# A GNN layer on one core: a fourth picked tile in every fourth half, and node transposes ahead of the first layer 1

## The chip, the cores and the metric

The kernel runs on one core of a Trainium2 chip. The metric is the device time of one execution in microseconds (us), as the median of several runs. The engines are TensorE (PE), VectorE (DVE), ScalarE (ACT), GpSimd (POOL) and SyncE (SP, here only a DMA queue).

## What is computed

A graph has 3125 nodes of 96 features and 103125 edges sorted by destination, with 17 attributes each.

```python
h = jnp.maximum(_layernorm(x, axis=-1), 0.0)
hid = jax.nn.relu(edge_attr @ W1.T + b1)          # layer 1, 17 -> 96
w = hid @ W2.T + b2                               # layer 2, 96 -> 96
msg = w * h[src]
agg = jax.ops.segment_sum(msg, dst, num_segments=3125)
out = x + jax.nn.relu(h @ Ws.T + bs + agg @ Wn.T + bn)
```

## The kernel before

**Tiles.** 128 edges are a tile, 4 tiles a block, 4 blocks a half (16 tiles), 2 halves a unit. There are 806 tiles, 202 blocks, 25 whole units and 2 blocks over. Every engine's program walks over blocks in turns, `turn(u, s)` with s from 0 to 7 in unit u; k is the half in the unit and q the block in the half. Some programs (SP, ACT, DVE) are loops over pairs of units, PE's is a loop over single units, POOL's over single units first and then over pairs.

**A turn.** PE does layer 1 of the next block (L669, one matmul of 512 columns), layer 2 of the block before (L685), and the scatter of the block before that (L697), in 8 slots; in each slot stand two or three pick matmuls. ACT applies the relu (L526), DVE multiplies layer 2's result by the rows of h (message, L904), makes the one-hot of the destinations (L919) and adds the scattered sums (L932). ACT and DVE also split the attributes into high, middle and low bf16 parts (`attr_hi`, `attr_mid`, `attr_r`, `attr_lo`), which SP transposes by DMA into `stackT` (L365), a half at a time, for layer 1.

**The rows of h.** Of the 16 tiles of a half, POOL gathers most by an indirect DMA per tile (L450) from `h_rows` in memory, which the kernel itself stores first. In the first half the first 12 tiles are gathered from x instead and normalized in place (`raw_statistics` on DVE, `raw_normalize` on ACT). The last 3 tiles of each half (not of the first) are picked by PE: DVE compares the source numbers with each of 25 node columns (`picks`, L879, 25 operations per half for all 3 tiles), and 25 matmuls per tile (L714) with the bf16 parts of h as the moving side add up the rows in one of two PSUM banks `ps_g`; DVE reduces the three parts into the gathered tile (`evacuate`, L912). `peg_bank` gives the tile's bank and `peg_reuse` how many tiles back the bank was last used, so that PE waits for that reduction. With 6 picked tiles per unit the banks alternate. In 11 halves one more tile, row tile 12, comes by 128 small DMAs issued on SP and ACT (L285) and one copy (L356).

**SP's order.** `load_half` loads the source numbers of a half (`srcb` for picks, `idx` for gathers, the latter after the gathers of the half before the last have landed), then `transpose` follows for the same half.

**The start.** x is loaded and normalized by DVE and ACT and stored to `h_rows`; then SP reloads x in another order for the end result (L381, L382), and only then issues the first transpose. PE transposes h into `hT` (25 transposes, 4 per PSUM bank, `node_task`, L640; ACT copies each bank, `node_evacuate`, L541): two tasks ahead of the first layer 1, the others in the turns of the first half. The middle and low parts of h for picks are made on ACT (L579) and DVE (L1032, L1048).

**The end of a unit.** Each unit also finishes 125 nodes (`final`, `chunk`, `finish`), in the fifth to seventh turns, which makes one turn of PE per unit about 0.44 us longer.

Of the kernel before, what the change touches and what calls it, by code (L numbers as in the profile page):

```python
# [19 lines left out]
PEG = (3, 3)  # L20
# [3 lines left out]
UPEG = sum(PEG)  # L24
PMAX = max(PEG)
# [12 lines left out]
RAW_BLOCKS = 3  # L38
# [7 lines left out]
assert AGGW >= N + WIN and KS <= P and 0 < REST <= HALF and TILES - UNITS * UNIT * BLOCK <= HTILES - PMAX  # L46
PICKS = PMAX * TILE
# [6 lines left out]
ROW_J = HTILES - PMAX - 1  # L54
ROW_TILES = [(2 * u + 1) * HTILES + ROW_J for u in range(3, UNITS, PAIR)]
ROW_GROUPS = len(ROW_TILES)
assert UNITS % PAIR == 1 and ROW_GROUPS == UNITS // PAIR - 1 and max(b for _, b in ROW_TURNS.values()) == TILE and HTILES - PMAX - ROW_J == 1


def peg_before(u, k):  # L60

    return UPEG * u + (0 if k else -PEG[0])


def peg_slices(k):

    work = [(j, c) for j in range(PEG[k]) for c in range(NC)]
    return [work[q * len(work) // HALF:(q + 1) * len(work) // HALF] for q in range(HALF)]


def peg_slot(k, q, slot):

    part = peg_slices(k)[q]
    return part[slot * len(part) // SLOTS:(slot + 1) * len(part) // SLOTS]
# [7 lines left out]
def peg_ends(k, q):  # L82

    return [j for j, c in peg_slices(k)[q] if c == NC - 1]


def peg_bank(k, j):
    return (j + k * PEG[0]) % BANKS


def peg_reuse(k, j):

    order = [peg_bank(a, b) for a in range(2) for b in range(PEG[a])] * 2
    at = UPEG + j + k * PEG[0]
    return next(d for d in range(1, at) if order[at - d] == order[at])


def gnn_layer(nc, x, src, src_rows, row_src, dst, attr, attr_rows, w1, w1_part, b1, w2, ws, wn, out):
# [10 lines left out]
    with ExitStack() as ctx:  # L109
# [28 lines left out]
        hT_v = hT[0:D, :].rearrange("d (p c) -> d c p", c=NC)  # L138
# [31 lines left out]
        srcb = [sb(f"srcb{k}", [NP, PICKS], i32) for k in range(2)]  # L170
        srcx = [sb(f"srcx{k}", [NP, PICKS], fp16) for k in range(2)]
        pick = [sb(f"pick{k}", [NP, NC, PMAX, PICK_ROW], bf16) for k in range(2)]
# [63 lines left out]
        def known(i):  # L236
            return isinstance(i, int)

# [5 lines left out]
        def landed(u, s):  # L244

            if known(u) and u < 0:
                return 0
            k, q = s // HALF, s % HALF
            each = max(0, min(BLOCK, HTILES - PEG[k] - q * BLOCK))
            first = BLOCK if k == 0 else each  # L250
            if known(u) and u == UNITS:
# [7 lines left out]
        def last_slot(eng, at):  # L259

            v, a = at
            if a == 0 and not (known(v) and v == 0):
                eng.wait_ge(row_copied, 16 * v)
            else:
                eng.wait_ge(gathered[UNIT - 1], 16 * v + 16 * (2 + a))
# [30 lines left out]
        assert max(c for k in range(2) for j, c in peg_slices(k)[0]) < NC * (HALF - 1) // HALF  # L296
        NODE_TASKS = -(-NC // 4)
        assert 2 < NODE_TASKS <= 2 * HALF
# [14 lines left out]
        def _(sp):  # L313
# [11 lines left out]
            def load_half(u, k, at=None, parts=(None, None), first=None):  # L325
# [3 lines left out]
                if not (known(u) and h == 0):  # L329
                    last_tiles = src_rows[bass.ds(h * HTILES + HTILES - PMAX, PMAX), :]  # L330
                    sp.dma_start(srcb[k][:, :], last_tiles.rearrange("t e -> (t e)").unsqueeze(0)  # L331
                                 .broadcast_to([NP, PICKS])).then_inc(srcb_in[k], 16)
# [43 lines left out]
            for q, (c0, c1) in enumerate(CHUNKS):  # L376
# [58 lines left out]
        def _(pool):  # L435
# [6 lines left out]
            def gather(u, k, tiles, raw=0):  # L442
# [3 lines left out]
                for j in range(tiles):  # L446
                    if raw and j == raw:
                        pool.wait_ge(h_out, 32 * len(CHUNKS))
                        pool.nop(nofuse=True)
                    pool.indirect_dma_start(  # L450
                        g_sb[k][:, j, :], None, x[:, :] if j < raw else h_dram[:, :],
                        bass.IndirectOffsetOnAxis(ap=idx_sb[k][:, j:j + 1], axis=0)
                    ).then_inc(gathered[HALF * k + j // BLOCK], 16)
# [30 lines left out]
        def _(act):  # L484
            a = nc.scalar

            def attr_hi(u, k):
# [4 lines left out]

            act.wait_ge(eps_set, 2)
# [7 lines left out]
                         scale=1.0 / D).then_inc(std_done, 1)  # L501

# [13 lines left out]

            def attr_mid(u, k):
                act.wait_ge(ar_done, 2 * u + k + 1)
                a.copy(stack[k][:, :, 3 * ED:6 * ED].rearrange("p t (n f) -> p t n f", n=3),  # L519
                       nat_r[:, :, :].unsqueeze(2).broadcast_to([P, HTILES, 3, ED])).then_inc(amid_done, 1)  # L520
# [17 lines left out]
            def node_evacuate(i):  # L538
                act.wait_ge(node_ps, i + 1)
                n = min(4, NC - 4 * i)  # L540
                a.copy(hT_v[:, 4 * i:4 * i + n, :],  # L541
                       ps_g[i % 2][0:D, 0:n * NP].rearrange("p (c n) -> p c n", c=n)).then_inc(node_sb, 1)

            def turn(u, s, last=False, part=None):
# [6 lines left out]
                if early and 2 * s + 2 < NODE_TASKS:  # L551
                    node_evacuate(2 * s + 2)
# [602 lines left out]
```

## Time and profile before

| | us |
|---|---|
| median of 3 runs | 836.23 |
| lowest, highest | 834.1, 837.03 |
| the profiled execution | 837.05 |
| its span in the profile | 835.2 |
| PE busy | 783.3 |
| POOL busy | 619.8 |
| DVE busy | 648.8 |
| ACT busy | 235.4 |

The profile is of one execution. Busy times of PE are modelled from pipelined matmuls, so its pace is better read from the distances of the starts. "issue" as a releaser means that the engine waited for nothing that the profile shows, such as its own sequencer between two DMA issues. PE's granted clock is at its upper level throughout; only in the first part of the run, up to 47 us, PE's matmuls last about twice as long as later.

### The profile page before, as it was taken

Reading aid. Unit: us, or ns where it says so; the run is one execution under the profiler, and the core shown is the slowest. Engines: PE = TensorE matmul, PEld = TensorE weight load, DVE = VectorE, ACT = ScalarE, POOL = GpSimd, SP = SyncE. Lnnn points to the kernel's source line nnn. Section 1 sums busy time; section 2 is a strip of 40 time slices with the busy share of each in tenths; the row PEclk is TensorE's granted clock in tenths of the full one; section 3 lists DMA queues with packets and bytes.
Section 4 is the critical chain, followed back from the end, with each engine's and each line's share of the span. In section 5 each row is a group of like instructions: output and inputs, shape, how many; then the busy total and the mean of one; then the engine's idle time right before and its main releaser. Section 6 shows DMA issues by size and latency. Waiting matters only on the chain.

```text
span 835.2 us, 27595 instructions
## 1 busy us (share of the span) xinstructions
PE 783.3 (94%) x7240; PEld 712.1 (85%) x7240; DVE 648.8 (78%) x2306; ACT 235.4 (28%) x372; POOL 619.8 (74%) x657
## 2 busy tenths in 40 slices
PE   1499999999999899999999999899999999899997
PEld 0499999998998898998998888799898898898996
DVE  8679878778778687787787777678777778787884
ACT  8722223222223122222223222222122222222221
POOL 6767777777777777777777777777777777777774
PEclk9999999999999999999999999999999999999997
DMA  7835444545544644544644544464454454454451
GB/s 203 153 76 110 99 84 99 112 85 97 113 84 85 122 85 88 111 95 88 119 88 88 105 101 88 88 117 89 84 114 97 83 114 96 83 103 106 91 116 31
DMA packets 161241, 83.37 MB, mean 100 GB/s; under 512 B 136750, under 2 KB 149920, under 8 KB 161166
## 3 DMA queue, kind: packets, MB, share of 16 engines
q1 hardware_dynamic: 136228, 49.46, 28.2%
q0 software_dynamic: 20736, 31.89, 20.2%
q10 hardware_dynamic: 4202, 1.36, 0.7%
q14 instruction: 70, 0.57, 0.2%
q8 instruction: 5, 0.08, 0.0%
HBM read 52.97 MB, written 2.40 MB: 66 GB/s over the span
## 4 chain that ended last, share of the span: by engine, by line
POOL 27%; PE 26%; SPq 19%; issue 17%; DMA 9%; DVE 2%; DVEq 0%; POOLq 0%
POOL gathered L450 27%; PE ps_g L714 15%; SPq L285 10%; PE ps_l L685 6%; DMA stackT<-stack 5%; PE ps_ag L697 3%; DMA gathered<-h_rows,idx 3%; SPq L278 3%; SPq L365 3%; PE ps_l L669 2%; SPq L343 1%; SPq L331 1%; SPq L382 1%; DVE stats L811 0%; SPq L323 0%
## 5 line engine op out<-in xcount | busy, mean ns | idle before, releaser
L450 POOL DMA_INDIRECT gathered<-h_rows,idx x636 | 606.0, 953 | 201.0 <-issue 187.3
L714 PE MATMUL ps_g<-h_part,pick 125*128 125x288 bf16 x3675 | 673.8, 286 | 0.0
L714 PEld LDWEIGHTS ps_g<-h_part,pick 125*128 125x128 bf16 x3675 | 359.0, 116 | 14.8
L879 DVE TENSOR_SCALAR pick<-srcx 125x384 bf16<-125x384 f16 x1250 | 344.2, 343 | 6.0 <-issue 3.9
L685 PE MATMUL ps_l<-w_sb,relu 97*128 97x96 f32 x1616 | 292.3, 264 | 0.0
L685 PEld LDWEIGHTS ps_l<-w_sb,relu 97*128 97x128 f32 x1616 | 266.5, 193 | 21.6
L697 PEld LDWEIGHTS ps_ag<-hot,msg 128*96 128x96 f32 x1616 | 230.5, 165 | 23.3 <-DVE msg L904 1.9
L697 PE MATMUL ps_ag<-hot,msg 128*96 128x32 f32 x1616 | 225.3, 222 | 1.7 <-DVE msg L904 1.7
L526 ACT ACTIVATE relu<-ps_l 96x512 f32<-96x512 f32 x202 | 119.7, 593 | 370.9 <-PE ps_l L669 210.5
L904 DVE TENSOR_TENSOR msg<-ps_l,gathered 128x384 f32<-128x384 f32 x202 | 112.1, 555 | 101.7 <-PE ps_l L685 81.4
L669 PE MATMUL ps_l<-stackT,w_s 122*96 122x512 bf16 x202 | 79.3, 392 | 30.5 <-DMA stackT<-stack 30.3
L519 ACT CAST stack<-nat_r 128x816 bf16<-128x816 f32 x52 | 45.7, 878 | 210.3 <-DVE nat_r L852 205.8
L912 DVE TENSOR_REDUCE gathered<-ps_g 128x96 f32<-128x288 f32 x147 | 65.6, 446 | 19.9 <-issue 19.9
L919 DVE TENSOR_TENSOR hot<-local,iota_f 128x128 f32<-128x128 f32 x202 | 57.3, 284 | 7.0 <-DVE srcx L866 1.9
L669 PEld LDWEIGHTS ps_l<-stackT,w_s 122*96 122x96 bf16 x202 | 25.1, 124 | 41.1 <-issue 36.5
L490 ACT CAST stack<-nat 128x816 bf16<-128x816 f32 x52 | 45.2, 869 | 0.3 <-DMA nat<-attr_half 0.3
L986 DVE SCALAR_TENSOR_TENSOR fin_sb<-ps_l,x_sb 125x96 f32<-125x96 f32 x25 | 6.4, 257 | 38.6 <-PE ps_l L685 35.8
L932 DVE TENSOR_TENSOR aggT<-aggT,ps_ag 96x32 f32 x202 | 35.1, 174 | 1.7 <-PE ps_ag L697 1.4
L858 DVE TENSOR_TENSOR stack<-nat_r,stack 128x272 bf16<-128x272 f32 x52 | 22.5, 432 | 0.0
L852 DVE TENSOR_TENSOR nat_r<-nat,stack 128x272 f32<-128x272 f32 x52 | 22.2, 426 | 0.1
L866 DVE TENSOR_SCALAR srcx<-srcb,first 125x384 f16<-125x384 int32 x50 | 21.1, 422 | 0.0
L450 POOL DMA_INDIRECT gathered<-x_in,idx x12 | 12.1, 1006 | 4.4 <-issue 3.4
(83 smaller groups left out, 123.4 us busy)
## 6 DMA issues: line engine op xcount, KB each, us to landing
row_sb<-h_rows SPq DMA_DIRECT2D x880, 0.4 KB
gathered<-h_rows,idx POOLq DMA_INDIRECT x636
srcb<-src_rows SPq DMA_DIRECT2D x51, 187.5 KB
row_sb<-h_rows ACTq DMA_DIRECT2D x528, 0.4 KB
nat<-attr_half SPq DMA_DIRECT2D x53, 136.0 KB
out_rows<-fin_sb ACTq DMA_DIRECT2D x24, 46.9 KB
x_sb<-x_in SPq DMA_DIRECT2D x1, 1050.0 KB
idx<-src_half SPq DMA_DIRECT2D x52, 8.0 KB
```

The source lines that it names most:

```text
L285: eng.dma_start(row_sb[p:p + 1, :], h_dram[bass.ds(r, 1), :]).then_inc(rows_in, 16)
L450: pool.indirect_dma_start(g_sb[k][:, j, :], None, x[:, :] if j < raw else h_dram[:, :], bass.IndirectOffsetOnAxis(ap=idx_sb[k][:, j:j + 1] ...
L519: a.copy(stack[k][:, :, 3 * ED:6 * ED].rearrange("p t (n f) -> p t n f", n=3), nat_r[:, :, :].unsqueeze(2).broadcast_to([P, HTILES, 3, ED] ...
L526: a.activation(r_sb[s % RBUFS][0:D, :], ps_l1[s % 2][0:D, :], ACT.Relu).then_inc(relu_done, 1)
L669: mm(ps_l1[s % 2][0:D, :], w1_s[:, :], stackT[k][0:KS, q * BLOCK:(q + 1) * BLOCK, :].rearrange("k t e -> k (t e)"), start=True, stop=True) ...
L685: last = mm(ps_l2[s % 2][:, j * D:(j + 1) * D], r_sb[s % RBUFS][:, j * TILE:(j + 1) * TILE], w2_sb[:, :], start=True, stop=True)
L697: last = mm(ps_ag[s % 2][0:D, 0:WIN], msg[s % 2][:, j, :], hot[s % 2][:, j, :], start=(j == 0), stop=(j == BLOCK - 1))
L714: last = mm(ps[:, 0:NPARTS * D], pick[k][:, c, at, 0:TILE], h_part[:, c].rearrange("p n f -> p (n f)"), start=(c == 0), stop=(c == NC - 1))
L879: last = v.tensor_scalar(pick[k][:, c, PMAX - PEG[k]:PMAX, 0:TILE], srcx[k][:, cols].rearrange("p (j e) -> p j e", e=TILE), float(c), None ...
L904: v.tensor_tensor(msg[s % 2][:, :, :], ps_l2[s % 2][:, 0:BLOCK * D].rearrange("p (j f) -> p j f", j=BLOCK), g_sb[k][:, q * BLOCK:(q + 1) * ...
L912: v.tensor_reduce(g_sb[k][:, HTILES - PEG[k] + j, :], ps_g[peg_bank(k, j)][:, 0:NPARTS * D].rearrange("p (n f) -> p f n", n=NPARTS), AX.X, ...
L919: v.tensor_tensor(hot[s % 2][:, :, :], local[:, bass.ds(b * BLOCK, BLOCK)].unsqueeze(2).broadcast_to([P, BLOCK, WIN]), iota_f[:, 0:WIN].un ...
```

## The change

- **Four tiles.** `PEG = (3, 3)` becomes `PEG = 3, PEGS = (3, 4)`: in the second half (k = 1) of the second unit of each pair (position `at[1] == 1`) PE picks 4 tiles, so POOL gathers 12 there; elsewhere all stays at 3. A pair has 13 picked tiles. The functions that count picked tiles take the place in the pair (`at`). In such a half each quarter holds 25 matmuls, one whole tile, and DVE reduces the tile after the next turn's message.
- **Banks.** `peg_bank` still alternates, so with 13 tiles the first tile of a pair falls on the bank of the tile just before it: `peg_reuse` is 1 there. In that turn slot 0 gets no picks.
- **Loops.** PE's loop runs over pairs of units. The first three units of POOL are written out.
- **First half.** All 16 tiles are gathered from x and normalized in place. The wait for the stored rows stands between the first and the second half.
- **Start.** `attr_r(0,0)`, `attr_mid(0,0)` and `attr_lo(0,0)` move ahead in DVE's and ACT's order; SP issues the first two transposes and the loads between them ahead of the reload of x. All 7 node tasks of PE stand in front of the first layer 1; ACT copies five of the banks before, two after the middle parts and the first relu. The copies write `hT` with node columns innermost. The copy of the destinations comes after the normalization; the third part of h is made at turn 2 and not 1.
- **The misfit count** (whether the windows of destinations suffice) is taken in unit 1 and not in the last.

```diff
-PEG = (3, 3)
+PEG = 3
+PEGS = (3, 4)
...
-RAW_BLOCKS = 3
+RAW_BLOCKS = HALF
...
+def peg(at, k):
+
+    return PEGS[1] if at[1] == k == 1 and not (known(at[0]) and at[0] < 0) else PEG
...
+def peg_slot(at, k, q, slot):
+
+    part, idle = peg_slices(at, k)[q], int(at[1] == k == q == 0)
+    n = SLOTS - idle
+    return part[(slot - idle) * len(part) // n:(slot - idle + 1) * len(part) // n] if slot >= idle else []
...
+def peg_bank(at, k, j):
+
+    n, a = at
+    first = 1 if known(n) and n < 0 else 0
+    return (PEG * (2 * a + k) + first + j) % BANKS
+
+
+def peg_reuse(at, k, j):
+
+    return 1 if at[1] == k == j == 0 else BANKS
...
-        hT_v = hT[0:D, :].rearrange("d (p c) -> d c p", c=NC)
+        hT_v = hT[0:D, :].rearrange("d (p c) -> d p c", c=NC)
...
+            transpose(0, 0)
+            load_attr(1, 0)
+            transpose(0, 1)
+            load_half(1, 0)
             sp.dma_start(x_sb[0:112, :], x_rows[0:112, :]).then_inc(row_io, 16)
             sp.dma_start(x_sb[112:NP, :], x_rows[112:NP, :]).then_inc(row_io, 16)
-            transpose(0, 0)
-            load_attr(1, 0)
-            for k in range(2):
-                transpose(k, 1 - k)
-                load_half(1, k)
+            transpose(1, 0)
+            load_half(1, 1)
...
-            gather(0, 0, HTILES, raw=RAW)
-            gather(0, 1, HTILES - PEG[1])
-            with pool.Fori(1, 1 + PAIR) as u:
-                gather(u, 0, HTILES - PEG[0])
-                gather(u, 1, HTILES - PEG[1])
+            gather(0, 0, HTILES, rows=x)
+            pool.wait_ge(h_out, 32 * len(CHUNKS))
+            gather(0, 1, HTILES - PEG)
+            gather(1, 0, HTILES - PEG)
+            gather(1, 1, HTILES - PEG)
+            gather(2, 0, HTILES - PEG)
+            gather(2, 1, HTILES - PEGS[1])
             with pool.Fori(1 + PAIR, UNITS, PAIR) as u:
-                gather(u, 0, HTILES - PEG[0])
-                gather(u, 1, HTILES - PEG[1] - 1)
-                gather(u + 1, 0, HTILES - PEG[0])
-                gather(u + 1, 1, HTILES - PEG[1])
+                gather(u, 0, HTILES - PEG)
+                gather(u, 1, HTILES - PEG - 1)
+                gather(u + 1, 0, HTILES - PEG)
+                gather(u + 1, 1, HTILES - PEGS[1])
...
-            attr_mid(0, 0)
             attr_hi(0, 1)
-            node_evacuate(0)
+            for i in range(NODE_EARLY):
+                node_evacuate(i)
             act.wait_ge(hr_done, 1)
             a.copy(h_part[:, :, 1], tmp_n[:, :, :]).then_inc(hmid_done, 1)
-            node_evacuate(1)
             attr_mid(0, 1)
+            relu(0, 0)
+            for i in range(NODE_EARLY, NODE_TASKS):
+                node_evacuate(i)
             act.wait_ge(raw_var, 1)
...
-            for i in range(2):
+            for i in range(NODE_TASKS):
                 node_task(i)
...
-            with pe.Fori(1, UNITS) as u:
-                for s in range(UNIT):
-                    turn(u, s)
+            def pair(n):
+                for a in range(PAIR):
+                    for s in range(UNIT):
+                        turn(unit_of((n, a)), s, at=(n, a))
+
+            pair(0)
+            with pe.Fori(1, UNITS // PAIR) as n:
+                pair(n)
...
                 if inside:
                     message(pu, ps, pos)
+                if q and four:
+                    for j in peg_ends(at, k, q - 1):
+                        evacuate(u, at, k, j)
```

## Rows read from the trace of the kernel before

**Rows 1.** The page, span and busy times of the engines.
```profile
span 835.2 us, 27595 instructions
PE 783.3 (94%) x7240; PEld 712.1 (85%) x7240; DVE 648.8 (78%) x2306; ACT 235.4 (28%) x372; POOL 619.8 (74%) x657
```
**Rows 2.** The page, the chain that ended last: shares of the span.
```profile
POOL 27%; PE 26%; SPq 19%; issue 17%; DMA 9%; DVE 2%; DVEq 0%; POOLq 0%
```
**Rows 3.** Groups by line: count, busy us, mean ns, idle before and releaser.
```profile
L450 POOL DMA_INDIRECT gathered<-h_rows,idx x636 | 606.0, 953 | 201.0 <-issue 187.3 <-DVE msg L904 8.4 <-DMA h_rows<-h_sb 3.5
...
L579 ACT CAST h_part<-tmp_n 125x2400 bf16<-125x2400 f32 x1 | 2.2, 2192 | 0.0
```
**Rows 4.** Timeline (start, us, what): layer 1 of blocks 8, 16, 17, 24, 200.
```profile
57.39 0.38 PE L669 MATMUL ps_l<-stackT,w_s 122*96 122x512 bf16 x1
...
88.06 0.38 PE L669 MATMUL ps_l<-stackT,w_s 122*96 122x512 bf16 x1
...
91.88 0.38 PE L669 MATMUL ps_l<-stackT,w_s 122*96 122x512 bf16 x1
...
118.74 0.38 PE L669 MATMUL ps_l<-stackT,w_s 122*96 122x512 bf16 x1
...
816.63 0.38 PE L669 MATMUL ps_l<-stackT,w_s 122*96 122x512 bf16 x1
```
**Rows 5.** Timeline of PE and DVE, the last turn of a half and on.
```profile
291.14 1.65 DVE L879 TENSOR_SCALAR pick<-srcx 125x384 bf16<-125x384 f16 x6
...
292.21 0.38 PE L669 MATMUL ps_l<-stackT,w_s 122*96 122x512 bf16 x1
...
293.31 0.36 PE L685 MATMUL ps_l<-w_sb,relu 97*128 97x96 f32 x2
...
293.88 0.36 PE L685 MATMUL ps_l<-w_sb,relu 97*128 97x96 f32 x2
...
294.28 0.56 DVE L904 TENSOR_TENSOR msg<-ps_l,gathered 128x384 f32<-128x384 f32 x1 [0.69 <-PE ps_l L685]
...
296.02 0.38 PE L669 MATMUL ps_l<-stackT,w_s 122*96 122x512 bf16 x1
...
297.22 0.45 DVE L912 TENSOR_REDUCE gathered<-ps_g 128x96 f32<-128x288 f32 x1
...
299.71 0.38 PE L669 MATMUL ps_l<-stackT,w_s 122*96 122x512 bf16 x1
```
**Rows 6.** Waits: engine line <- awaited, us in total, times, longest.
```profile
PE ps_l L669 <- DMA stackT<-stack: 30.3, 16, 13.0
```
**Rows 7.** Timeline of the start, with SyncE's queue (SPq).
```profile
18.11 5.77 SPq L382 DMA_DIRECT2D x_sb<-x_in  x1
...
22.22 0.98 POOL L450 DMA_INDIRECT gathered<-h_rows,idx  x1 [3.51 <-DMA h_rows<-h_sb]
...
23.34 1.08 ACT L541 COPY hT<-ps_g 96x500 f32<-96x500 f32 x1
...
23.97 4.12 SPq L365 DMA_TRANSPOSE stackT<-stack  x1
...
29.24 2.65 DVE L1048 TENSOR_TENSOR h_part<-tmp_n,h_part 125x2400 bf16<-125x2400 f32 x1
...
31.43 0.63 PE L669 MATMUL ps_l<-stackT,w_s 122*96 122x512 bf16 x1 [13.02 <-DMA stackT<-stack]
...
32.10 0.59 ACT L526 ACTIVATE relu<-ps_l 96x512 f32<-96x512 f32 x1 [3.61 <-PE ps_l L669]
...
37.25 0.56 DVE L904 TENSOR_TENSOR msg<-ps_l,gathered 128x384 f32<-128x384 f32 x1 [5.36 <-PE ps_l L685]
...
44.60 0.64 PE L669 MATMUL ps_l<-stackT,w_s 122*96 122x512 bf16 x1
```
**Rows 8.** Timeline of the end: the last message on DVE.
```profile
827.52 0.56 DVE L904 TENSOR_TENSOR msg<-ps_l,gathered 128x384 f32<-128x384 f32 x1 [1.59 <-DMA gathered<-h_rows,idx]
```
**Rows 9.** The page, DMA queues: packets, MB, share of 16 engines.
```profile
q14 instruction: 70, 0.57, 0.2%
```

More of the change, by code:

```diff
@@ new lines, with known, place, before @@
+PAIR_PEG = 2 * PAIR * PEG + 1
+def known(i):
+    return isinstance(i, int)
+def place(u):
+    return (u - 1) // PAIR, (u - 1) % PAIR
+def before(at):
+    return (at[0], at[1] - 1) if at[1] else (at[0] - 1, PAIR - 1)
+def behind(at):
+    return (at[0], at[1] + 1) if at[1] < PAIR - 1 else (at[0] + 1, 0)
+def peg(at, k):
+    return PEGS[1] if at[1] == k == 1 and not (known(at[0]) and at[0] < 0) else PEG
+def peg_before(at, k):
+    n, a = at
+    return 0 if known(n) and n < 0 else PAIR_PEG * n + PEG * (1 + 2 * a + k)
@@ L68, in peg_slices, with peg_after @@
+def peg_after(at, k):
+    n, a = at
+    return 0 if known(n) and n < 0 and (n, a, k) != (-1, 1, 1) else peg_before(at, k) + peg(at, k)
+def peg_slices(at, k):
+    work = [(j, c) for j in range(peg(at, k)) for c in range(NC)]
     return [work[q * len(work) // HALF:(q + 1) * len(work) // HALF] for q in range(HALF)]
-def peg_slot(k, q, slot):
-    part = peg_slices(k)[q]
-    return part[slot * len(part) // SLOTS:(slot + 1) * len(part) // SLOTS]
+def peg_slot(at, k, q, slot):
+    part, idle = peg_slices(at, k)[q], int(at[1] == k == q == 0)
+    n = SLOTS - idle
+    return part[(slot - idle) * len(part) // n:(slot - idle + 1) * len(part) // n] if slot >= idle else []
@@ L77, in picks_before, with peg_ends @@
 def picks_before(h, q):
     return HALF * (h - 1) + 1 + q
[L82 to L95, printed above, removed]
+def peg_ends(at, k, q):
+    return [j for j, c in peg_slices(at, k)[q] if c == NC - 1]
+def peg_bank(at, k, j):
+    n, a = at
+    first = 1 if known(n) and n < 0 else 0
+    return (PEG * (2 * a + k) + first + j) % BANKS
@@ L440, in _, with gather @@
             pool.iota(lim_i[:, :], [[NP, LIMS], [0, UNIT]], base=-NP, channel_multiplier=0).then_inc(iota_set, 1)
-            def gather(u, k, tiles, raw=0):
+            def gather(u, k, tiles, rows=h_dram):
                 pool.wait_ge(idx_in[k], 16 * u + 16)
@@ L717, in gather, with turn @@
                         last.then_inc(peg_done, 1)
-            def turn(u, s, last=False):
+            def turn(u, s, last=False, at=None):
                 early = known(u) and u == 0 and s < HALF
-                if early and 2 * s + 2 < NODE_TASKS:
-                    node_task(2 * s + 2)
                 if not (last and s == REST - 1):
@@ L868, in src_offsets, with picks @@
                 dve.wait_ge(srcx_done, h + 1)
-            def picks(u, k, q, part):
-                h = 2 * u + k
+            def picks(u, k, q, part, at):
+                count = peg(at, k)
                 if q == 0 and part == 0:
-                    wait_count(dve, peg_done, peg_before(u - 1, k) + PEG[k])
-                cols = slice((PMAX - PEG[k]) * TILE, PICKS)
+                    wait_count(dve, peg_done, peg_after(before(at), k))
+                rows = slice(PEGS[k] - count, PEGS[k])
+                cols = slice(rows.start * TILE, rows.stop * TILE)
                 c0, c1 = NC * q // HALF, NC * (q + 1) // HALF
@@ L962, in turn @@
                 if adds:
-                    aggregate(qu, qs, at)
+                    aggregate(qu, qs, win)
                 if s == CHUNK_S and not (known(u) and u == 0):
                     chunk(u - 1)
-                if 0 < q < HALF - 1:
-                    for j in peg_ends(k, q) if not (last or known(u) and 2 * u + k == 0) else []:
-                        evacuate(u, k, j)
+                if 0 < q < HALF - 1 and not four:
+                    for j in peg_ends(at, k, q) if not (last or known(u) and 2 * u + k == 0) else []:
+                        evacuate(u, at, k, j)
                 if q == 2 and more:
```

168 lines of the change are left out of this document (79 added, 89 removed).

## The prediction, made before the changed kernel was run

> **What bounds the kernel now.** I read the page first [rows 1]: TensorE (PE) is busy 94% of the span, GpSimd (POOL) 74%, VectorE (DVE) 78%. The chain of waits names POOL first [rows 2], so the first guess would be that gathers set the pace and that taking gathers away pays. The groups by line show why it is named [rows 3]: one gather is 0.953 us, the sequencer spends 0.30 us between two ("issue", 187.3 us in all), so a gather costs 1.25 us. A pair of units has 51 of them in the steady part (13, 12 and a row tile by other means, 13, 13), 51 x 1.25 = 63.7 us.
>
> Then PE's own pace, by the starts of the layer 1 matmul, one per turn [rows 4]. Block 8 starts at 57.39 us, block 16 at 88.06, block 24 at 118.74: 30.67 us per unit, equal to 0.01 us where nothing is late, or 61.34 us per pair. Inside a turn [rows 5] PE has no gap: a turn with 19 picks lasts 3.81 us (292.21 to 296.02), the next with 18 lasts 3.69 us (to 299.71). So one pick is **0.12 us**. A slot of a layer 2 pair and three picks takes 0.57 us (293.31 to 293.88), which leaves 0.21 us for the pair; layer 1 takes about as much. PE works at its own pace there, and the two engines are nearly matched: 63.7 against 61.3 us. From block 8 to block 200 (816.63 us) the run takes 759.24 us, while 24 units of 30.67 are 736.1: **23.1 us** of PE's time in the middle are waits. 17 us of them are for transposed attributes (30.3 us in 16 times, of which 13.02 at the start [rows 6, 7]); SyncE's queue holds those behind index loads that wait for landed gathers, so they come from POOL's lateness.
>
> **The change, part by part.**
>
> Gathers. A second half of every second unit (12 of them) has 4 picked tiles instead of 3, so POOL issues 12 fewer: 12 x 1.25 = 15 us. A pair is 50 x 1.25 = 62.4 us. In the first half all 16 gathers read x, so the wait of 3.51 us for the stored rows [rows 7] falls behind the last of them (it would come at about 23.7 us, the rows were there at 22.2). This is worth nothing by itself beyond the 23.1 us of waits: PE cannot go below its own pace.
>
> Picks. 12 tiles x 25 matmuls x 0.12 us = **36 us** more on PE. Nothing hides them: the turn has no gap. The pair's floor becomes 61.34 + 3.0 = 64.3 us, above POOL's 62.4. So PE becomes the bound, and the 23.1 us of waits go (I keep **1 us** for stray late transposes, 0 to 6; in the first three units, where POOL was still ahead, there were none).
>
> A new wait. There are two PSUM banks for picked tiles, and 13 tiles a pair is odd. The fourth tile and the first tile of the next half fall on the same bank, so `peg_reuse` is 1 there: PE may start that tile only when DVE has reduced the one before. The change leaves slot 0 of that turn without picks, so PE has layer 1 and two layer 2 pairs, 3 x 0.21, say 0.7 us, to do first. DVE is later than that: in the same place before, its reduction starts 1.20 us after PE's turn began and takes 0.45 (296.02 to 297.22 [rows 5]), because it follows the message (2.07 us after the turn before began), the one-hot, seven picks and the last attribute part. With the change this turn of PE is 0.72 us longer, the message starts 0.24 later (two picks more ahead of it) and another reduction stands in front (0.36, as the next instruction starts 0.1 before its end): 1.20 + 0.24 + 0.36 - 0.72 = 1.08, done at 1.53, seen at about 1.6. PE stands 0.9 us, with its layer 2, scatter and the message that DVE waits for queued behind the wait. 12 times: **11 us** (bounds 0 if DVE gets there first, 16 at 1.3 us each).
>
> DVE. Picks four tiles wide for that half: six take 1.65 us now [rows 5], 0.26 us each beyond the first; a third more elements add an estimated 0.07 us, 25 x 0.07 = 1.7 us a pair, in turns of PE of 3.81 us. The fullest of these turns (reduction, message, source offsets, one-hot, picks, sum, about 3.6 us) grows to about 4.1, the next has 0.6 us to spare. I take it at nothing; uncovered it would be 0.3 us x 12 = 4 us. The matmuls and the check for misfits moved to unit 1 are under 0.5 us and on no path there.
>
> The end. The last message waited 1.59 us for its gather [rows 8]. POOL now starts the last six gathers when message 195 is done and finishes about four turns early, so the message follows layer 2 at about 825.4 instead of 827.52: **-2.1 us** (0 to 2.1).
>
> The start. Layer 1 waits until 31.43 us for a transpose that was issued only at 23.97, behind the reload of x (5.77 us of SyncE's queue) [rows 7]. With the low attribute part made right after the normalization and the transpose ahead of the reload, it is issued at about 18 and lands after as long as before, 31.43 - 23.97 = 7.5, at about 25.5. But then node transposes stand in front of it: seven rounds through two banks, paced by ScalarE's (ACT) copies of 1.08 us [rows 7], five of which end at about 25.4. So layer 1 starts near 25.8, almost 6 us earlier. It does not all arrive. ACT still has the middle part of h (2.2 [rows 3]), an attribute copy and the relu (1.5), and the last two copies (1.4, the second of one transpose only) ahead of the square root that the raw statistics need, and these wait for the sixteenth gather (the twelfth ended at 22.22 - 3.51 = 18.7, four more are issued until 23.7 and landed near 27.5, an estimate). I get the first shift at 31.5 and, behind source offsets and six picks, the first message at about 33.8 instead of 37.25. Then the third part of h (2.65 us on DVE [rows 7]), which used to fill DVE's wait for layer 2, stands between the first two messages. By DVE's order the turn of block 5 starts at about 41 instead of 44.60. I take **-4 us**. Bounds: -1 if the transposes land late (they share the queues with h's stores), -7.5 if the whole lead of layer 1 and PE's earlier full clock come through.
>
> The new copy writes four neighbouring floats per node and reads PSUM at a stride, where the old one wrote single floats 100 bytes apart. The old one takes 1.08 us for 500 elements, while a relu of 512 in a row takes 0.59 [rows 7]; I keep 1.08 and let 0.59 count in the lower bound. The Trainium skill ("SBUF — State Buffer", section Door 1: The DMA port swizzle, in its note on cachelines) says that SBUF runs at full rate only for consecutive hits of a 16-byte line, and PSUM of an 8-byte line. The slow old copy agrees with its first half. By that half seven new copies would save about 3 us on ACT and the start would give -6 us; by the second half the strided reads take the penalty over and it stays -4.
>
> **Sum**, against the profiled execution's span of 835.2: 835.2 - 23.1 + 1 - 2.1 - 4 + 36 + 11 = 854.0. The profiled execution's time is 837.05, and the median of the runs 836.23, 1.0 above the span; so 854.0 + 1.0 = **855.0 us**, 2.2% slower.
>
> **The rivals.**
>
> A, the bank wait is hidden: DVE reduces the fourth tile before PE's 0.7 us are over. For it, the slot left free is there to cover just that; against it, the reduction begins at 1.20 in nearly every undisturbed unit. Without the 11 us it gives 844.
>
> B, more than PE's own work remains: DVE does not keep up in the turns with wide picks (4 us), the transposes stay late once a pair (12 x 1 us), or the start gives nothing. Together some 8 to 15 us: 867. For it, SyncE's queue is full of row gathers; against it, SyncE no longer waits for late gathers.
>
> C, the other side: POOL really is the bound, as the chain says, and picks on PE fill gaps that its modelled ends hide. Then a pair shrinks by 1.25 us and the first wait goes: 835.2 - 15 - 3.5 + 1.0 = 818. It decides if a pick costs little: with the 11 + 1 us of waits and gains of 29.2 us (23.1 + 2.1 + 4) the change breaks even at (29.2 - 12) / 300 = 0.057 us per pick. The two turn lengths speak for 0.12, and PE's unit of exactly 30.67 us speaks against gaps.
>
> D, the longer loop. PE's body grows to two units, with half as many branches back. The turn that spans the loop's end is 3.82 us (88.06 to 91.88 [rows 4]), as any other, so a branch costs nothing to win; the instruction queue moved 70 packets and 0.57 MB in the whole run [rows 9], 21 bytes for each of the 27595 instructions executed [rows 1], so most were run from what had been loaded before. If the doubled body were loaded anew at each of 11 branches, each would cost a part of a DMA's latency; the nearest row is the last gather's landing, 1.59 us waited for [rows 8], so 11 x 1.6 = 18 us and 873. The Trainium skill ("Runtime: NRT & Kernel Launch", section Instruction fetch mechanics) says that a taken branch to a target outside the fetched window stalls for a fetch. The trace of before disagrees for a body of one unit (3.82 us across the branch); for two units only the run can tell, and by the rule it is 873.
>
> **How the numbers follow.** My forecast 0.68 (848 to 861: the start's bounds of +3 and -3.5, and the bank wait's 16 us with no stray waits above it); A 0.14; B 0.10; D 0.03; C 0.02; the remaining 0.03 is a start much better than I can build, with A, near the old time. The range takes in all of the forecast and about half of A and of B, 0.80 together: 845 to 864. A comparison of this kernel can tell about 0.3%, 833.7 to 838.7 us. Faster: C and a third of the last case, 0.03; within it: the rest of that case, 0.02; slower: 0.95.
>
> **What would show it.** Right: units of 30.67 us where the half has three tiles and a pair of about 65.3; turns of 4.53 us in the halves with four tiles; a reduction on DVE about 1.1 us after the turn's start, and PE idle 0.9 us before the first pick of every second unit; POOL waiting for messages in every half; layer 1's waits for the transposes almost gone; layer 1 first at 25 to 27 us and block 8 at 52 to 55. Wrong: four-tile turns much shorter than 4.5 us, POOL without waits, or a gap of PE at the loop's end.

## The result, and the profile after

The changed kernel takes **892.83 us** (median of 4 runs, 891.21 to 895.33) against 835.28 us before (4 runs, 834.1 to 837.03): a ratio of **1.0692**, interval 1.0664 to 1.0719. The forecast was 855.0, with 845 to 864 as its range. The direction was right, the size was not: 57.5 us slower where 19 were forecast. A few executions fall into a slower state with a lower granted clock (one of e4_busy_wait took 1021 us); all times and ratios here leave them out.

The page of the changed kernel, its span, busy times, granted clock by slices, the chain and two groups:

```profile
span 890.7 us, 28115 instructions
...
PE 834.6 (94%) x7540; PEld 753.4 (85%) x7540; DVE 646.9 (73%) x2322; ACT 234.2 (26%) x376; POOL 615.7 (69%) x645
...
PEclk9699999999989999999999999998999999998999
...
PE 88%; issue 4%; DVE 4%; POOL 2%; DVEq 1%; DMA 0%; ACT 0%; POOLq 0%
...
L481 POOL DMA_INDIRECT gathered<-h_rows,idx x620 | 596.6, 962 | 253.1 <-issue 183.2
L746 PE MATMUL ps_g<-h_part,pick 125*128 125x288 bf16 x3975 | 724.4, 290 | 30.8 <-DVE gathered L948 30.8
```

Against [rows 1 to 3]: POOL is no longer in the chain (27% before, 2% now), PE is 88% of it (26% before). There are 300 picks more (3975), and PE now has idle time in front of picks, 30.8 us. The mean granted clock of the run is 0.964 (0.992 before), and the slices show it falling again and again, where before only the last one was low.

The waits of the changed kernel (engine and line, awaited, total us, times, longest):

```profile
POOL gathered L481 <- DVE msg L940: 68.7, 38, 5.4
...
PEld ps_g L746 <- DVE gathered L948: 32.7, 12, 3.6
PE ps_g L746 <- DVE gathered L948: 30.8, 12, 3.4
...
DVE gathered L948 <- issue: 20.4, 10, 2.6
```

POOL waits for messages 68.7 us (8.4 before), so it is ahead. PE's waits for transposes in the middle, 17 us before, are gone: one of 1.4 us at the start is left. Twelve waits for the reduction (L948) have come, 32.7 us by the weight loads. The last line is the key to the rest: in ten of the reductions VectorE itself sat idle before it, for no reason that the profile shows.

One such place, the end of a four-tile half (PE and DVE):

```profile
254.05 0.38 PE L700 MATMUL ps_l<-stackT,w_s 122*96 122x512 bf16 x1
254.27 0.58 PE L716 MATMUL ps_l<-w_sb,relu 97*128 97x96 f32 x4
...
254.76 0.43 DVE L840 TENSOR_TENSOR stack<-nat_r,stack 128x272 bf16<-128x272 f32 x1
257.77 0.46 DVE L948 TENSOR_REDUCE gathered<-ps_g 128x96 f32<-128x288 f32 x1 [2.57 <-issue]
258.28 0.13 PEld L746 LDWEIGHTS ps_g<-h_part,pick 125*128 125x128 bf16 x2 [3.60 <-DVE gathered L948]
...
264.06 0.38 PE L700 MATMUL ps_l<-stackT,w_s 122*96 122x512 bf16 x1
```

The turn begins at 254.05. VectorE ends the attribute part at 255.19 and then does nothing for 2.57 us before the reduction that PE waits for. Between these two instructions stands the end of VectorE's loop over pairs. PE picks again at 258.28 and reaches the next turn at 264.06: the turn lasted 10.01 us, where 3.7 and the wait of 3.6 make 7.3. (The weight loads are taken for the wait here, since they go ahead of the matmuls; where the clock did not fall, a pair grew by just their 2.94 us, not by the 2.77 of the matmuls.) The granted clock there, by stretches (us, busy time of PE, PEld, DVE, ACT, POOL, then PEclk, DMA share, GB/s):

```profile
254.00:256.00 2.00, 0.85 (x7) 0.66 (x5) 1.20 (x5) 0.03 (x1) 1.64 (x2) 1.00 0.30 76
256.00:258.00 2.00, 0.00 (x0) 0.00 (x0) 0.23 (x1) 0.59 (x1) 1.20 (x2) 0.77 0.76 150
258.00:259.00 1.00, 0.72 (x4) 0.63 (x5) 0.23 (x1) 0.00 (x0) 0.00 (x0) 0.50 1.29 151
...
263.00:264.00 1.00, 1.00 (x7) 0.82 (x6) 0.69 (x3) 0.00 (x0) 0.88 (x1) 0.54 0.75 92
264.00:266.00 2.00, 2.00 (x19) 1.86 (x18) 0.00 (x0) 1.36 (x2) 1.39 (x3) 1.00 0.69 163
```

In the wait the clock goes from its upper level (2.4 GHz) to the lower (1.2 GHz), and it stays there until almost 264, for 5.6 us of work that then runs at half pace. That is another 2.7 us.

**The bill.** Turn (0, 7), in which layer 1 of block 8 runs, starts at 51.60 us (57.39 before), and the last turn with picks at 876.58 (816.63 before, block 200). Between them: 824.98 us. 24 units of 30.67 are 736.1 as before, the fourth tiles 12 times 3.09 or 37.1 (the 3.09 is measured in e7_third_unrolled below), and 51.8 us are left. In spans: 835.2 - 5.8 (start) + 65.7 (middle: -23.1 + 37.1 + 51.8 = 65.8) - 4.4 (end) = 890.7. Of the 51.8, 32.7 are PE's waits before picks, by its weight loads; I read the other 19 as the clock. Pair by pair it is the same: what a pair has beyond 64.43 us and its wait is, for the ten pairs with a long wait, 0.0 in the one whose clock holds, 1.5 to 1.7 us in the five with a shorter fall and 2.7 to 3.0 in the four with a longer one, 19.4 in all.

### The profile page after: what moved, and what is told of

It is laid out like the page before. It is cut to its first block, busy times and chain, and to the rows that moved or that the text cites. A ratio compares the mean times of both kernels' runs of the same rounds, so it can differ in the third digit from the quotient of the medians.

```text
span 890.7 us, 28115 instructions
## 1 busy us (share of the span) xinstructions
PE 834.6 (94%) x7540; PEld 753.4 (85%) x7540; DVE 646.9 (73%) x2322; ACT 234.2 (26%) x376; POOL 615.7 (69%) x645
## 4 chain that ended last, share of the span: by engine, by line
PE 88%; issue 4%; DVE 4%; POOL 2%; DVEq 1%; DMA 0%; ACT 0%; POOLq 0%
PE ps_g L746 54%; PE ps_l L716 18%; PE ps_ag L728 11%; PE ps_l L700 5%; DVE pick L915 2%; POOL gathered L481 2%; DVE gathered L948 1%; PE ps_l L692 1%; PE ps_l L686 1%; DVE stack L840 0%; DVEq L961 0%; DVE hot L955 0%; DMA gathered<-x_in,idx 0%; DMA idx<-src_half 0%; DVEq L1097 0%
## 5 line engine op out<-in xcount | busy, mean ns | idle before, releaser
L481 POOL DMA_INDIRECT gathered<-h_rows,idx x620 | 596.6, 962 | 253.1 <-issue 183.2
L746 PE MATMUL ps_g<-h_part,pick 125*128 125x288 bf16 x3975 | 724.4, 290 | 30.8 <-DVE gathered L948 30.8
L746 PEld LDWEIGHTS ps_g<-h_part,pick 125*128 125x128 bf16 x3975 | 392.9, 116 | 57.9 <-DVE gathered L948 32.7
L915 DVE TENSOR_SCALAR pick<-srcx 125x384 bf16<-125x384 f16 (+1 forms) x1250 | 335.1, 335 | 17.7 <-issue 17.7
L716 PEld LDWEIGHTS ps_l<-w_sb,relu 97*128 97x128 f32 x1616 | 269.7, 196 | 21.6
L728 PEld LDWEIGHTS ps_ag<-hot,msg 128*96 128x96 f32 x1616 | 236.3, 168 | 23.5 <-DVE msg L940 0.9
L728 PE MATMUL ps_ag<-hot,msg 128*96 128x32 f32 x1616 | 228.3, 224 | 0.6 <-DVE hot L955 0.3
L948 DVE TENSOR_REDUCE gathered<-ps_g 128x96 f32<-128x288 f32 x159 | 71.0, 447 | 20.4 <-issue 20.4
L955 DVE TENSOR_TENSOR hot<-local,iota_f 128x128 f32<-128x128 f32 x202 | 57.5, 285 | 6.9 <-DVE srcx L901 1.8
L901 DVE TENSOR_SCALAR srcx<-srcb,first 125x512 f16<-125x512 int32 (+1 forms) x50 | 22.6, 452 | 0.0
L481 POOL DMA_INDIRECT gathered<-x_in,idx x16 | 17.4, 1088 | 5.7 <-issue 4.6
```

The source lines that it names most:

```text
L481: pool.indirect_dma_start(g_sb[k][:, j, :], None, rows[:, :], bass.IndirectOffsetOnAxis(ap=idx_sb[k][:, j:j + 1], axis=0)).then_inc(gather ...
L716: last = mm(ps_l2[s % 2][:, j * D:(j + 1) * D], r_sb[s % RBUFS][:, j * TILE:(j + 1) * TILE], w2_sb[:, :], start=True, stop=True)
L728: last = mm(ps_ag[s % 2][0:D, 0:WIN], msg[s % 2][:, j, :], hot[s % 2][:, j, :], start=(j == 0), stop=(j == BLOCK - 1))
L746: last = mm(ps[:, 0:NPARTS * D], pick[k][:, c, PEGS[k] - peg(at, k) + j, 0:TILE], h_part[:, c].rearrange("p n f -> p (n f)"), start=(c == ...
L915: last = v.tensor_scalar(pick[k][:, c, rows, 0:TILE], srcx[k][:, cols].rearrange("p (j e) -> p j e", e=TILE), float(c), None, ALU.is_equal)
L948: v.tensor_reduce(g_sb[k][:, HTILES - peg(at, k) + j, :], ps_g[peg_bank(at, k, j)][:, 0:NPARTS * D].rearrange("p (n f) -> p f n", n=NPARTS ...
```

## The experiments

The theory: the end of VectorE's loop puts 1.9 to 2.6 us of idle time right in front of the reduction that the bank wait is for, and a PE idle for 3 us loses its clock. Rivals: the clock falls by the heavier load of picks; PE's own loop over two units costs time; the order of work on VectorE makes the wait.

### e1_third_bank: no bank wait

```diff
-        ps_ag = [bank(f"ps_ag{k}") for k in range(2)]
-        ps_g = [bank(f"ps_g{k}") for k in range(BANKS)]
+        ps_agg = bank("ps_ag")
+        ps_ag = [ps_agg[:, 0:WIN], ps_agg[:, WIN:2 * WIN]]
+        ps_g = [bank(f"ps_g{k}") for k in range(3)]
...
+    i = PEG * (2 * a + k) + j
+    return 2 if i == PAIR_PEG - 1 else i % BANKS
...
-                    wait_count(pe, agg_done, b - 1)
+                    wait_count(pe, agg_done, b)
```

> The changed kernel with a bank of its own for the thirteenth picked tile of each pair (the two scatter targets now share one PSUM bank, so the scatter waits for one more sum), so the first tile of a pair no longer waits for the reduction just before it. Theory (the bank wait and the clock that falls after it cost 52.9 us): PE's pair is 61.34 + 3.06 = 64.4 us throughout, the granted clock stays at its upper level, span 890.7 - 52.9 = 838 us, about the time of the kernel before. Rival (PE's longer loop or the higher load of picks lowers the clock): pairs stay near 70 us and the clock still falls once a pair, 880 us or more.

Measured: 858.88 us, ratio 1.0281 (1.0250 to 1.0312), span 857.1. 33.6 us of span are gone, but 838 was missed by 19. The clock stays up from the start to the last few us (page of e1_third_bank), and PE now waits elsewhere (its timeline):

```profile
PEclk9699999999999999999999999999999999999999
```
```profile
256.30 0.46 DVE L950 TENSOR_REDUCE gathered<-ps_g 128x96 f32<-128x288 f32 x1 [2.27 <-issue]
...
260.12 0.24 PEld L730 LDWEIGHTS ps_ag<-hot,msg 128*96 128x96 f32 x2 [1.57 <-issue]
260.15 0.33 PE L730 MATMUL ps_ag<-hot,msg 128*96 128x32 f32 x2 [1.29 <-DVE aggT L970]
```

VectorE's 2.27 us at its loop's end are still there. The bank wait is gone, but the scatter, which with one bank must wait for one more sum, takes over a part: from the third on, pairs last 65.7 to 66.2 us instead of 64.4. That is 15 of the 19 us; block 8's turn starts 2.2 us later than in the changed kernel, and the end takes 1.2 us more. The rival that PE's load or longer loop lowers the clock fails; that the loop's end on VectorE would hurt only through the bank wait fails too.

### e2_three_tiles: the change without the fourth tile

```diff
-PEGS = (3, 4)
+PEGS = (3, 3)
...
-    return PEGS[1] if at[1] == k == 1 and not (known(at[0]) and at[0] < 0) else PEG
+    return PEG
```

> The changed kernel with three picked tiles in every half: the new start, 16 raw gathers and PE's loop over pairs stay, the fourth tile, the bank wait and the empty slot go. Theory: POOL has 51 gathers a pair again and sets the pace with PE, no wait for a bank; the start saves 3.5 to 5.8 us, span 829 to 832 us, clock at its upper level. Rival (PE's longer loop costs something at each branch): gaps at the pair's end and more than 840 us. Rival (the start's lead is lost because POOL is the bound): 834 or 835 us.

Measured: 834.07 us (10 runs), ratio 0.9986 (0.9973 to 0.9998), span 831.4. PE's pair without a wait is 61.34 us here too, with the loop over two units, so that loop costs nothing. The turn of block 8 starts at 51.86 us, 5.5 earlier than before, but the medians gain only 0.8 us (834.07 against 834.9 for the kernel before on the same chip; the 3.8 us between the two profiled spans are mostly the spread of the kernel before, 831.4 to 835.7). From block 8 on PE is again held up for transposes, as the waits of e2_three_tiles show, and most of the lead is waited away; I put this down to POOL's 51 gathers a pair.

```profile
PE ps_l L697 <- DMA stackT<-stack: 16.1, 15, 2.6
```

### e3_dve_unrolled: no loop end on VectorE

```diff
-            with dve.Fori(1, UNITS // PAIR) as n:
-                pair(n)
+            for n in range(1, UNITS // PAIR):
+                pair(n)
```

> The changed kernel with VectorE's loop over pairs written out, nothing else. Theory (the reduction that PE waits for stands behind the end of VectorE's loop, where VectorE idles 1.9 to 2.6 us): the reduction starts about 1.1 us after PE's turn instead of 3, PE waits about 0.9 us a pair, too short for the clock to fall, span 838 + 11 = 849 us. Rival (the wait is the order of work on VectorE, or the clock falls by load): no change, 885 us or more.

Measured: **852.88 us**, ratio 1.0209 (1.0179 to 1.0238), span 851.3. One written-out loop on an engine that is busy 73% takes 40 us off the changed kernel. The bank wait remains at the length of the forecast (timeline of e3_dve_unrolled):

```profile
253.46 0.38 PE L700 MATMUL ps_l<-stackT,w_s 122*96 122x512 bf16 x1
...
254.18 0.43 DVE L840 TENSOR_TENSOR stack<-nat_r,stack 128x272 bf16<-128x272 f32 x1
254.53 0.45 DVE L948 TENSOR_REDUCE gathered<-ps_g 128x96 f32<-128x288 f32 x1
...
258.12 0.38 PE L700 MATMUL ps_l<-stackT,w_s 122*96 122x512 bf16 x1
```

The reduction starts 1.07 us after PE's turn and follows its forerunner at once. The turn lasts 4.66 us, and each of the eleven pairs after the first 65.37 or 65.38. The clock does not fall between the start and the last 1.1 us. So the loop's end is the cause of two of the three microseconds, and none of the twelve waits of 0.9 us costs the clock.

### e4_busy_wait: the same wait, PE kept at work

```diff
+                if at[1] == k == q == slot == 0 and not known(at[0]):
+                    wait_count(pe, evac_done, peg_before(at, k) - 1)
+                    for _ in range(22):
+                        mm(ps_g[1][0:D, NPARTS * D:512], h_part[:, 0, 0, :],
+                           h_part[:, 0].rearrange("p n f -> p (n f)")[:, 0:512 - NPARTS * D], start=True, stop=True)
```

> The changed kernel with 22 extra matmuls of 224 columns on PE in the empty slot of each pair of the loop (11 times), ahead of the bank wait; their result is not used. They fill about 2.4 us of the 3 us in which PE waits, so the wait still ends when the reduction is done. Theory (the clock falls because PE stands idle): the clock stays at its upper level, the wait itself stays, the span falls by about 20 us to 870 us although PE has more to do. Rival (the clock falls by load, or at the loop's end whatever PE does): the clock falls as before or more, 890 us or above.

Measured: 875.65 us, ratio 1.0479 (1.0437 to 1.0522), span 873.8: with 242 matmuls **more** its span is 16.9 us shorter than the changed kernel's. A turn at the pair's start lasts 6.6 to 6.9 us, the 3.7 of its work and 3 of wait. Around one of them (windows of e4_busy_wait, columns as above):

```profile
256.00:258.00 2.00, 2.00 (x22) 1.97 (x20) 1.26 (x6) 0.06 (x1) 1.57 (x2) 1.00 0.30 76
258.00:260.00 2.00, 1.12 (x12) 0.96 (x10) 0.46 (x1) 0.59 (x1) 1.25 (x2) 1.00 0.72 140
260.00:262.00 2.00, 2.00 (x20) 1.81 (x20) 0.80 (x2) 0.00 (x0) 0.00 (x0) 1.00 1.36 176
```

The clock holds at 1.00 through the same place. The clock's fall is caused by PE's idleness. The ten pairs with the long wait are 20.0 us shorter together than in the changed kernel, as expected; the rest of the run is 3.1 us longer: 1.15 in the one pair of the loop whose wait had been short, 0.9 up to block 8 and 1.1 in the end.

### e5_wait_alone: the bank wait with three tiles

```diff
 def peg_reuse(at, k, j):
 
-    return BANKS
+    return 1 if at[1] == k == j == 0 else BANKS
```

The other line of its difference to e2_three_tiles brings the empty slot 0 back.

> The kernel with three picked tiles everywhere and the new start (e2_three_tiles), to which only the wait of the changed kernel is added back: the first tile of each pair waits for the reduction of the tile just before it, slot 0 of that turn is empty. No pick more than before. Theory (the wait of 3 us behind VectorE's loop end and the clock that falls after it are dear by themselves, 4.5 to 5 us a pair): 51.5 + 736 + 11 x 5 + 16 = 858 us, against 831.4 without the wait; the clock falls about once a pair. Rival (the clock fell because PE was loaded with more picks): only the waits remain, about 836 us, clock up. Rival (POOL's slack takes the wait in): 831 us.

Measured: 858.37 us, ratio 1.0268 (1.0244 to 1.0292), span 855.1. Not one pick more than e2_three_tiles and 23.7 us longer. The waits are in total those of the changed kernel within 0.1 us, and the clock falls beside nine of the ten long ones (waits, then windows, of e5_wait_alone):

```profile
PEld ps_g L743 <- DVE gathered L945: 32.8, 12, 3.2
PE ps_g L743 <- DVE gathered L945: 30.8, 12, 3.1
```
```profile
250.00:252.00 2.00, 0.82 (x5) 0.79 (x6) 0.46 (x1) 0.59 (x1) 1.70 (x2) 0.83 0.30 63
252.00:254.00 2.00, 2.00 (x12) 1.64 (x11) 0.49 (x2) 0.00 (x0) 1.39 (x3) 0.50 1.23 180
254.00:256.00 2.00, 2.00 (x18) 1.78 (x17) 1.84 (x8) 0.00 (x0) 1.56 (x2) 0.82 0.85 172
```

So the fourth tile's load is not needed for it. Between blocks 8 and 200 this kernel has 52.7 us over 24 units of 30.67, of which 32.8 are the wait. The rise is less than that because e2_three_tiles itself has 26.5 us there, of waits for transposes and four falls of the clock, and these disappear behind the bank wait.

### e6_three_unrolled: is VectorE's loop end dear by itself?

The edit of e3_dve_unrolled on e2_three_tiles.

> Three picked tiles everywhere with the new start, and VectorE's loop written out. Theory (without the bank wait nobody on the path waits behind VectorE's loop end, and POOL's 51 gathers a pair are the bound): as e2_three_tiles, 829 to 832 us span. Rival (VectorE's loop end costs the kernel something in any version): 5 us or more less.

Measured: 834.49 us, ratio 0.9982 (0.9966 to 0.9997), span 832.4, the same as with the loop. The 2 us a pair that cost 40 us in the changed kernel cost nothing where nobody on the path waits behind them.

### e7_third_unrolled: the bare price of the fourth tile

Both e1_third_bank and e3_dve_unrolled.

> Four tiles with the bank of its own and VectorE's loop written out. In e1_third_bank the shared scatter bank waited for a sum that stood behind VectorE's loop end; that should go. Theory (a pick is 0.12 us of PE and nothing else is left): every pair is 61.34 + 3.06 = 64.4 us, span 851.3 (e3) - 12 x 1.0 = 839 us, still slower than three tiles. Rival (the merged scatter bank costs by itself): pairs of 65 us or more.

Measured: 845.20 us, ratio 1.0107 (1.0083 to 1.0131), span 843.8. All pairs but the first (64.29) last 64.43 us, 61.34 + 3.09, as a pick of 0.12 us asks (blocks 24 and 40, timeline of e7_third_unrolled):

```profile
119.45 0.38 PE L702 MATMUL ps_l<-stackT,w_s 122*96 122x512 bf16 x1
...
183.88 0.38 PE L702 MATMUL ps_l<-stackT,w_s 122*96 122x512 bf16 x1
```

The span is 4.8 us above the expectation, outside the pairs: block 8's turn starts at 55.16 us, against 53.04 in e3_dve_unrolled, from which the expectation had started (1.9 us of the lag are there before the first turn with picks, which lasts 6.65 us here and 6.44 there; I did not look for its cause), and the end from block 200's turn on takes 15.6 us against 14.0. The rest is the wait taken off, 11.2 us and not 12. Without any wait the fourth tile in every pair is still slower than the kernel before.

### e8_old_copy: does the new layout of the node copies matter?

e3_dve_unrolled with the old order of `hT_v` in the copy, so that single floats are written 100 bytes apart.

> e3_dve_unrolled with the old layout of ScalarE's copies of the transposed nodes (the old stride of single floats in SBUF), so that they take 1.08 us again and not 0.61. Nothing else. Theory (the cheaper copies carry what the start gave beyond the 4 us forecast): layer 1 starts about 1 us later and block 8 0.5 to 2 us later, span 852 to 853 us. Rival (the copies are hidden behind the transpose of the attributes and the sixteenth gather): 851.3 us.

Measured: 852.88 us, the same as e3_dve_unrolled (span 850.8 against 851.3). The copies take twice as long again, two in 2.13 us (timeline of e8_old_copy) against 0.61 us each in the changed kernel (its groups):

```profile
19.11 2.13 ACT L575 COPY hT<-ps_g 96x500 f32<-96x500 f32 x2
```
```profile
L575 ACT COPY hT<-ps_g 96x500 f32<-96x500 f32 (+1 forms) x7 | 3.9, 606 | 0.8 <-PE ps_g L671 0.8
```

Layer 1 starts at 25.06 us instead of 24.61, but block 5's turn, the first with picks, at 39.17 instead of 38.98: most of the difference is hidden by then. Block 8's turn even starts earlier, at 52.63 instead of 53.04, because PE's matmuls reach their full pace at about 43.6 us here and at 44.7 there. So up to the picks the slower copies cost 0.2 us, near the rival; behind that the two runs also differ in PE's pace.

### e9_every_second_pair and e10_three_all_unrolled: the right dose

With nothing waiting, PE needs 61.34 us for a pair of three-tile halves and POOL 63.6; with a fourth tile it is 64.4 and 62.4. Taking it in every second pair only should bring both near 63.

```diff
-    return PEGS[1] if at[1] == k == 1 and not (known(at[0]) and at[0] < 0) else PEG
+    return PEGS[1] if at[1] == k == 1 and at[0] > 0 and at[0] % 2 == 1 else PEG
...
-            with pe.Fori(1, UNITS // PAIR) as n:
-                pair(n)
+            for n in range(1, UNITS // PAIR):
+                pair(n)
```

The loops of SyncE and GpSimd are written out in the same way; e10_three_all_unrolled has `return PEG` in the first place and is otherwise equal.

> The fourth tile in every second pair only (6 times), with a bank of its own (as e7_third_unrolled), no bank wait and no empty slot; the loops of TensorE, VectorE, GpSimd and SyncE over pairs written out so that the place can depend on the pair. Theory (PE 61.34 us a pair or 64.4 with the fourth tile, POOL 63.6 or 62.4): both engines come to about 63 us a pair, 12 x 0.5 = 6 us less than with three tiles everywhere (831.4 us span), so 824 to 828 us, and the only version clearly faster than the kernel before. Rival (late transposes and the bound change within a pair, so the averages don't help): 831 us. Rival (written out loops cost PE for its instructions): gaps on PE and more than 835 us.

> The same kernel as e9_every_second_pair with three picked tiles in every pair: tells what writing out the loops does by itself. Theory: as e2_three_tiles and e6_three_unrolled, 830 to 833 us span. Rival (written out loops help or hurt by themselves): 3 us or more away from that.

Measured, 12 runs each on one chip: 833.74 us for e9_every_second_pair, ratio **0.9965** (0.9948 to 0.9982), span 832.0; 835.61 us for e10_three_all_unrolled, ratio 0.9986 (0.9971 to 1.0001), span 834.5. The dose gives about 2 us, not 6. Most three-tile pairs run at 61.36 us and four-tile pairs at 64.41. From block 8 to block 200 it is 761.81 us against 762.91: the 26.8 us that PE loses there with three tiles beyond its own pace shrink to 7.2, and the picks take 18.5 back. So the middle gains 1.1 us in these two executions; the other 1.4 of their 2.5 us of span lie ahead of block 8, where the two programs pick alike, and may be chance. It has the lowest ratio here, a third of a percent under the kernel before, but its interval overlaps with those of e2_three_tiles and e6_three_unrolled.

## Why the prediction was wrong, point by point

**What bounds the kernel: right.** PE at its own pace, a pick at 0.12 us. Turns of four-tile halves last 4.54 us and 4.55 (4.53 forecast), and e7_third_unrolled runs at 64.43 us a pair (64.3 forecast), which makes the picks 37.1 us instead of 36. The chain's first name, POOL, was not where the time could be won: e7_third_unrolled takes gathers away, has no wait left, and is slower than e2_three_tiles.

**The 23.1 us of waits in the middle: right.** They went, with 0 us left over instead of 1.

**The bank wait: this step failed.** The prediction took the start of the reduction from one place, 1.20 us after PE's turn [rows 5], and held it for all. That place stood in the middle of VectorE's loop body. The bank wait falls on a pair's boundary, where VectorE's loop ends, and there it starts some two microseconds later. The trace of before has it. Its waits and one of the ten such places in its timeline, which the prediction did not use:

```profile
DVE gathered L912 <- issue: 19.9, 10, 2.4
```
```profile
314.72 0.46 DVE L912 TENSOR_REDUCE gathered<-ps_g 128x96 f32<-128x288 f32 x1 [1.86 <-issue]
```

Nobody waited for those reductions then, so they cost nothing, and the mean over 147 reductions does not show them. At the boundaries the wait is 3.07 us, ten times, and about 1 us at the first two, where VectorE has not yet gone round its loop: 32.7 us where 11 were forecast, beyond the stated bound of 16. With the loop written out (e3_dve_unrolled) the wait is 0.95 us (65.38 - 64.43; the forecast pair was 65.3), the run takes 852.88 us, and the reduction starts 1.07 us after the turn (1.08 forecast).

**The clock: a term that was missing.** Nothing in the prediction priced what an idle PE costs beyond the idle time. It is 19 us by the bill and 20 by the ten pairs of e4_busy_wait. It hangs on the failed step: no wait of 0.9 us was followed by a fall, and nine of the ten of about 3 us were, here and in e5_wait_alone. The kernel before had shown it once. Its clock is not at the upper level throughout: it falls at 532.4 us, after PE has waited 2.44 us for a transpose, and layer 1 then takes 0.66 us instead of 0.38:

```profile
532.40 0.66 PE L669 MATMUL ps_l<-stackT,w_s 122*96 122x512 bf16 x1 [2.44 <-DMA stackT<-stack]
```

It falls once more at 825.9 us, in the end of the run.

**The miss as a sum,** in spans, 890.7 against 854.0: the bank waits +21.7 (32.7 for 11), the clock +19.1 (for nothing), the picks +1.1, the waits in the middle -1, the start -1.8, the end -2.3, together 36.8. The forecast's own bounds do not add up to its 848 to 861 either: the start's +3 and the bank wait's +5, less the stray 1, give 862, and -3.5 and -1 give 850.5. Neither reaches the measured time.

**The start: right within its bounds.** -5.8 us at block 8 against -4. Layer 1 starts at 24.77 (25.8 forecast), the first message at 31.70 (33.8) and block 5's turn at 38.65 (about 41). The prediction had the copies as the brake of layer 1, but it waited last for the transpose (1.41 us), and by e8_old_copy the old copies cost 0.45 us at layer 1 and 0.2 at block 5. By the Trainium skill ("SBUF — State Buffer", section Door 1: The DMA port swizzle) consecutive hits of a 16-byte line run at full rate, and 0.61 against 1.08 us agrees with that half of the rule. The price that the prediction drew from the other half, on 8-byte lines in PSUM, did not come: the strided reads take 0.61 us, a relu of 512 in a row 0.59.

**The end: -4.4 us** against -2.1. From block 200's turn to the last message it is 8.98 us instead of 10.89, although the turn with picks is 0.7 longer (-1.9 where -2.1 was forecast). From there to the first store of the end result it is 3.03 instead of 3.84: PE was at its lower level there in the kernel before (from 825.9 us) and is not now, as the last scatter shows (before, then after):

```profile
828.37 1.46 PE L697 MATMUL ps_ag<-hot,msg 128*96 128x32 f32 x8 [1.19 <-DVE msg L904]
```
```profile
886.42 0.83 PE L728 MATMUL ps_ag<-hot,msg 128*96 128x32 f32 x8 [0.27 <-DVE msg L940]
```

The last 1.7 us come after the store was issued (2.10 instead of 3.81 to the end of the span); their cause stays open.

**VectorE's wider picks at nothing: right in its effect, wrong in its reason.** e3_dve_unrolled has pairs equal to 0.01 us. But the prediction added an estimated 0.07 us to a wider pick, and it is 0.06 us shorter: the picks over four tiles start 0.20 us apart, those over three 0.26. Six of them in the changed kernel take 1.30 to 1.42 us, where six narrow ones took 1.65 [rows 5]:

```profile
230.55 1.30 DVE L915 TENSOR_SCALAR pick<-srcx 125x512 bf16<-125x512 f16 x6
```

Why the wider one is quicker was not tested.

**The rivals.** A (wait hidden) did not come. B (867) came by none of its causes. C: a pick costs 0.12 us, not under 0.057. D (873) was the nearest in size, by luck: PE's loop over two units shows no gap at its end. The stall at a loop's end that it looked for exists, on another engine, and stood in the trace of before. The Trainium skill ("Runtime: NRT & Kernel Launch", section Instruction fetch mechanics) says that a taken branch outside the fetched window stalls for a fetch. VectorE's 1.5 to 2.6 us at its loop's end agree with it in place, and they vanish when the loop is written out; that it is a fetch and not something else the sequencer does there was not tested. PE's loop end, with 61.34 us pairs in e2_three_tiles, shows no such stall.

## What to carry to other kernels

A new wait is priced at the places where it will fall, not at a typical one: read who releases it in each distinct position of the loop body, its last instruction and its first above all, since a delay that no one waited for leaves no trace in means and chains. A PE wait has a second price once it is long enough for the granted clock to fall, as the work after it runs at half pace; if it can't be removed, useful or even useless matmuls in it can be cheaper than idleness (e4_busy_wait). And with two engines within 4% of each other, moving work from one to the other could give no more than the small difference here, and only in the right dose.

## What was unexpected about the hardware

- VectorE idles 1.5 to 2.6 us at each of the ten branches back of a loop whose body is 16 turns, in each kernel that has the loop, and 0 when it is written out. PE's loop of 16 turns shows nothing of the kind.
- A PE idle for 3 us lost its clock in most cases but not in all: at 190.24 us in the changed kernel a wait of 2.94 us was followed by turns at full pace (its pair lasted 67.38 us, 64.43 + 2.94), while one of 2.87 us at 328.29 was followed by a fall. In e5_wait_alone the one long wait without a fall was the longest, 3.24 us at 716.98. So among waits of this length the length alone does not decide; what does stays open.
- In the kernel before, PE's first turn with picks (from 44.60 us [rows 7]) lasted 5.17 us and its early matmuls took about twice their later time, while the granted clock of that stretch is shown as 1.00. In the changed kernel the same turn lasts 5.34 us, and its early matmuls are as slow, with 0.50 shown from 25 to 42 us. So the granted clock in the records does not tell all of PE's pace at the start.
